# Per-token stage: the value products of four small chunks on GpSimd, maxima and reciprocal used later; causal stage: row split moved

## The diff under test

The value products of the four smallest chunks (256 or 512 elements per partition) run on GpSimd in place of VectorE, two chunks behind its shifts; since GpSimd takes them from SBUF, VectorE copies the last eight value rows of both halves out of PSUM once a tile. The scans stand one chunk later, their turning two (behind the first reciprocal, in the same step of ScalarE), the second `finish`, the projection and the residual two. The scratch of `maxima` is the PSUM bank of the sums in place of the bank of the keys. In the causal stage the split stands before the tenth mask, and two more of the maxima that belong to the job after the next are taken early.

```diff
--- before.py
+++ after.py
@@ -321,7 +321,7 @@
         U, G = len(units), len(groups)
         STEPS = 4 * G
         ST_SLOTS, ST_BANK, O_BANK, ITEM_BANK = 3, 0, 3, 4
-        EARLY, EARLY_ROWS, TURN_ITEM, PAD_ITEM = 5, 3, 6, 8
+        EARLY, EARLY_ROWS, TURN_ITEM, PAD_ITEM = 7, 5, 6, 8
         DIAGONAL = [at for at, (half, sbk) in enumerate(groups) if sbk * P >= 512 * half]
         masked = sem("masked", len(DIAGONAL))
         ready = sem("ready")
@@ -409,11 +409,11 @@
             split(0)
             for n in range(JOBS):
                 for at in DIAGONAL:
+                    if at == 9 and n + 1 < JOBS:
+                        split(n + 1)
                     mask(n, at)
                     if at == 2 and n >= 1:
                         combine(n - 1)
-                    if at == 9 and n + 1 < JOBS:
-                        split(n + 1)
             combine(JOBS - 1)
             pool.wait_ge(out_step.sem, out_step.at(JOBS - 1, 2))
 
@@ -867,6 +867,10 @@
     for j in range(0, FIRST // 2, ROWS):
         CH += [(1, j, FIRST - j), (1, FIRST - ROWS - j, ROWS + j)]
     N = len(CH)
+    ON_POOL = [c for c in range(N) if CH[c][2] <= 2 * ROWS]
+    POOL_LAG, VALUES_AT = 2, 1
+    pool_evs = lambda c: sum(1 for d in ON_POOL if d <= c)
+    dve_evs = lambda c: c + 1 - pool_evs(c)
     BEGIN = (0, 16)
     AHEAD = 4
     P_SLOTS, EV_SLOTS = 8, 4
@@ -874,9 +878,9 @@
     Q_BANK, T_BANK, V_BANK, ACC_BANK = 0, 1, 2, 4
     HALF = HID // 2
     INVERT0_AT, INVERT1_AT = 20, 4
-    FINISH0_AT, FINISH1_AT, PROJECT_AT, RESIDUAL_AT = 19, 3, 4, 6
-    XT_AT, KEY_AT, KEY_TAKEN_AT = 5, (7, 9), (10, 12)
-    HJ_AT, SCAN_AT, TURN_BACK_AT = (13, 15), (14, 16), 18
+    FINISH0_AT, FINISH1_AT, PROJECT_AT, RESIDUAL_AT = 19, 5, 6, 8
+    XT_AT, KEY_AT, KEY_TAKEN_AT = 5, (9, 11), (12, 14)
+    HJ_AT, SCAN_AT, TURN_BACK_AT = (14, 16), (15, 17), 20
     Q1_AT, Q0_AT, V1_AT, V0_AT = 11, 19, 16, 23
     with ExitStack() as ctx:
         sb = lambda n, s, d=F32: ctx.enter_context(nc.sbuf_tensor("b_" + n, s, d))
@@ -893,6 +897,7 @@
         rden = sb("rden", [P, 2, HALF])
         oT = sb("oT", [P, 2, HALF])
 
+        last_values = sb("last_values", [P, 2, 2 * ROWS, H])
         p_ring = sb("p_ring", [P, P_SLOTS, ROWS * FIRST * H])
         ev_ring = sb("ev_ring", [P, EV_SLOTS, ROWS * FIRST * H])
         xn = p_ring[:, 0].rearrange("p (n d) -> p n d", n=TILES)
@@ -918,7 +923,9 @@
         product = sem("product", N)
         shifted = sem("shifted", N)
         exp_done = sem("exp_done", N)
-        ev_done = sem("ev_done", N)
+        ev_done = sem("ev_done", N - len(ON_POOL))
+        ev_done_pool = sem("ev_done_pool", len(ON_POOL))
+        last_values_ready = sem("last_values_ready", 2)
         p_summed = sem("p_summed", N)
         ev_summed = sem("ev_summed", N)
         invert_step = sem("invert_step", 4)
@@ -963,7 +970,11 @@
                 half, j0, n = CH[c]
                 if c >= P_SLOTS or not first:
                     dve.wait_ge(p_summed.sem, p_summed.at(it, c - P_SLOTS + 1))
-                    dve.wait_ge(ev_done.sem, ev_done.at(it, c - P_SLOTS + 1))
+                    freed = (it, c - P_SLOTS) if c >= P_SLOTS else (it - 1, c - P_SLOTS + N)
+                    if freed[1] in ON_POOL:
+                        dve.wait_ge(ev_done_pool.sem, ev_done_pool.at(freed[0], pool_evs(freed[1])))
+                    else:
+                        dve.wait_ge(ev_done.sem, ev_done.at(freed[0], dve_evs(freed[1])))
                 if c == 0:
                     dve.wait_ge(key_taken.sem, key_taken.at(it, 2))
                 nc.vector.tensor_tensor(chunk(p_ring, c), over_rows(ps[:, Q_BANK], c),
@@ -978,15 +989,13 @@
                 nc.vector.tensor_tensor_scan(kmin[:, cols], k["reset_min"][:, 0:HALF], ps[:, T_BANK], 0.0,
                                              ALU.max, ALU.min).then_inc(scan_done.sem, 1)
 
-            def maxima(it, half, last=False):
+            def maxima(it, half):
 
                 q = ps[:, Q_BANK].rearrange("p (i h) -> p i h", h=H)
-                t = ps[:, T_BANK].rearrange("p (i h) -> p i h", h=H)
+                t = ps[:, ACC_BANK + 2 * half + 1].rearrange("p (i h) -> p i h", h=H)
                 at = lambda r: r[:, half * FIRST:(half + 1) * FIRST, :]
                 dve.wait_ge(q_psum.sem, q_psum.at(it, half + 1))
                 dve.wait_ge(turned_back.sem, turned_back.at(it, 2))
-                if half == 1 and not last:
-                    dve.wait_ge(key_taken.sem, key_taken.at(it + 1, 2))
                 nc.vector.tensor_tensor(m[:, half], q, at(kmaxr), ALU.mult).then_inc(m_step.sem, 1)
                 nc.vector.tensor_tensor(t, q, at(kminr), ALU.mult).then_inc(m_step.sem, 1)
                 dve.wait_ge(m_step.sem, m_step.at(it, 3 * half + 2))
@@ -997,6 +1006,14 @@
                 dve.wait_ge(invert_step.sem, invert_step.at(it, 2 * half + 2))
                 dve.wait_ge(ev_summed.sem, ev_summed.at(it, 16 if half == 0 else N))
                 nc.vector.tensor_tensor(oT[:, half], ps[:, ACC_BANK + 2 * half], rden[:, half], ALU.mult).then_inc(finished.sem, 1)
+
+            def take_last_values(it, first):
+
+                if not first:
+                    dve.wait_ge(ev_done_pool.sem, ev_done_pool.at(it, 0))
+                for back, end in enumerate((C, FIRST)):
+                    nc.vector.tensor_copy(last_values[:, back].rearrange("p j h -> p (j h)"),
+                                          ps[:, V_BANK + end // C, HALF - 2 * ROWS * H:HALF]).then_inc(last_values_ready.sem, 1)
 
             def residual(it):
                 dve.wait_ge(o_psum.sem, o_psum.at(it, 1))
@@ -1011,13 +1028,15 @@
                         multiply(*coming, first and c + AHEAD < N)
                     if c == 0:
                         dve.wait_ge(v_psum.sem, v_psum.at(it, 2))
-                    dve.wait_ge(exp_done.sem, exp_done.at(it, c + 1))
-                    if c >= EV_SLOTS or not first:
-                        dve.wait_ge(ev_summed.sem, ev_summed.at(it, c - EV_SLOTS + 1))
-                    nc.vector.tensor_tensor(chunk(ev_ring, c), chunk(p_ring, c), over_queries(values(c), c),
-                                            ALU.mult).then_inc(ev_done.sem, 1)
+                        take_last_values(it, first)
+                    if c not in ON_POOL:
+                        dve.wait_ge(exp_done.sem, exp_done.at(it, c + 1))
+                        if c >= EV_SLOTS or not first:
+                            dve.wait_ge(ev_summed.sem, ev_summed.at(it, c - EV_SLOTS + 1))
+                        nc.vector.tensor_tensor(chunk(ev_ring, c), chunk(p_ring, c), over_queries(values(c), c),
+                                                ALU.mult).then_inc(ev_done.sem, 1)
                     if begins:
-                        maxima(coming[0], BEGIN.index(coming[2]), last)
+                        maxima(coming[0], BEGIN.index(coming[2]))
                         multiply(*coming, first and c + AHEAD < N)
                     if not first and c == FINISH1_AT:
                         finish(it - 1, 1)
@@ -1059,9 +1078,27 @@
                 nc.gpsimd.tensor_tensor(pc, pc, over_rows(m[:, half].rearrange("p i h -> p (i h)"), c),
                                         ALU.subtract).then_inc(shifted.sem, 1)
 
+            def weigh(it, c, first):
+
+                half, j0, n = CH[c]
+                back = 0 if half == 0 else 1
+                at = C - 2 * ROWS if half == 0 else FIRST - 2 * ROWS
+                pool.wait_ge(last_values_ready.sem, last_values_ready.at(it, 2))
+                pool.wait_ge(exp_done.sem, exp_done.at(it, c + 1))
+                if c >= EV_SLOTS or not first:
+                    pool.wait_ge(ev_summed.sem, ev_summed.at(it, c - EV_SLOTS + 1))
+                nc.gpsimd.tensor_tensor(chunk(ev_ring, c), chunk(p_ring, c),
+                                        over_queries(last_values[:, back, j0 - at:j0 - at + ROWS, :], c),
+                                        ALU.mult).then_inc(ev_done_pool.sem, 1)
+
             def tile(it, buf, first, last):
                 for c in range(N):
                     shift(it, c)
+                    if c - POOL_LAG in ON_POOL:
+                        weigh(it, c - POOL_LAG, first)
+                for c in range(N - POOL_LAG, N):
+                    if c in ON_POOL:
+                        weigh(it, c, first)
 
             pool.wait_ge(stat_step.sem, 5)
             nc.gpsimd.tensor_tensor(st[:, 3, :], st[:, 2, :], k["pw"][:, 0:TILES], ALU.pow).then_inc(rstd_ready.sem, 1)
@@ -1187,17 +1224,21 @@
                         queries(it, buf, 1)
                     if not last and c in HJ_AT:
                         if c == HJ_AT[0]:
-                            pe.wait_ge(m_step.sem, m_step.at(it, 6))
+                            pe.wait_ge(key_taken.sem, key_taken.at(it + 1, 2))
                         keys_by_head(it + 1, 1 - buf, HJ_AT.index(c))
                     if not last and c == V1_AT:
```

(10 more changed lines are left out.)

## What the kernel has to compute

```python
x = x + attn_a(layernorm(x))   # causal differential attention, 2 x 1024 tokens
x = x + ffn(layernorm(x))
x = x + attn_b(layernorm(x))   # per-token attention, below
x = x + ffn(layernorm(x))

def attn_b(x):                 # H, C = 16, 64
    Q = (x @ Wq + bq).reshape(b, s, H, C) / sqrt(C)
    K = (x @ Wk + bk).reshape(b, s, H, C)
    V = (x @ Wv + bv).reshape(b, s, H, C)
    scores = einsum('bshq,bshk->bshqk', Q, K)   # 64 x 64 per token and head
    scores = where(triu(ones((C, C)), 1), -inf, scores)
    w = softmax(scores)
    return einsum('bshqk,bshk->bshq', w, V).reshape(b, s, H * C) @ Wo + bo
```

## Baseline

| what | before |
|---|---|
| time, median of 3 | 2248.83 us |
| the profiled execution, its time and span | 2247.19 us, 2245.5 us |
| busy: TensorE / VectorE / ScalarE / GpSimd | 84% / 84% / 49% / 63% |
| one per-token tile: turning (L1083) first at 1245.3 and sixth at 1708.1 us, / 5 | 92.6 us |
| 91 us of the stage (1400 to 1491): VectorE / GpSimd / ScalarE / TensorE busy | 84.17 / 76.87 / 44.45 / 78.27 us |
| value product or score product of 2048 elements per partition | 2.28 us |
| mean exponential of a chunk (L1097) | 1.41 us |
| the three operations of `maxima`, mean | 0.68, 0.69, 0.69 us |
| causal stage: VectorE waits for the added rows (L580 for L462) | 19.8 us in 14 |

### Profiler output for the unedited kernel

One profiled execution on the slowest core, in us unless ns is written; L12 is line 12 of the kernel. 1 busy time (PEld: TensorE's weight loads), 2 busy tenths in 40 slices (PEclk: granted clock), 3 DMA queues, 4 the chain that ended last, 5 costly groups with the idle time before them and its releaser, 6 DMA issues. The chain is left out here.

```text
span 2245.5 us, 35597 instructions
## 1 busy us (share of the span) xinstructions
PE 1893.1 (84%) x14176; PEld 1405.2 (63%) x14226; DVE 1888.0 (84%) x1607; ACT 1106.6 (49%) x1448; POOL 1415.5 (63%) x661
## 2 busy tenths in 40 slices
PE   2899999999565978889889898888888989889886
PEld 1344444443253767767778787776777777777785
DVE  6877888777345989989899899998999989999884
ACT  2366666666412454454545544445544555444540
POOL 5122222222113987978879788797897987979871
PEclk8899999999866999999999999999999989999996
DMA  3300000000000000000000000000000000000000
GB/s 96 61 7 6 8 8 8 5 5 1 1 0 0 1 1 1 1 2 1 1 2 1 1 1 2 1 1 2 1 1 2 1 1 1 2 1 1 1 1 19
DMA packets 10981, 14.46 MB, mean 6 GB/s; under 512 B 4656, under 2 KB 7632, under 8 KB 10672
## 3 DMA queue, kind: packets, MB, share of 16 engines
q1 hardware_dynamic: 9264, 11.31, 2.1%
q10 hardware_dynamic: 1536, 0.63, 0.1%
HBM read 4.57 MB, written 1.05 MB: 3 GB/s over the span
## 5 line engine op out<-in xcount | busy, mean ns | idle before, releaser
L1059 POOL TENSOR_TENSOR b_p_ring<-b_p_ring,b_m 128x2048 f32<-128x2048 f32 (+7 forms) x384 | 1251.4, 3300 | 244.3 <-DVE b_p_ring L969 243.0
L1097 ACT ACTIVATE b_p_ring<-b_p_ring 128x2048 f32<-128x2048 f32 (+7 forms) x384 | 532.3, 1411 | 654.1 <-POOL b_p_ring L1059 652.5
L1160 PE MATMUL b_ps<-k_ident,b_ev_ring 128*128 128x128 f32 (+6 forms) x4608 | 606.5, 283 | 162.9 <-DVE b_ev_ring L1017 157.5
L1160 PEld LDWEIGHTS b_ps<-k_ident,b_ev_ring 128*128 128x128 f32 (+6 forms) x4608 | 510.0, 139 | 237.2 <-DVE b_ev_ring L1017 211.2
L1017 DVE TENSOR_TENSOR b_ev_ring<-b_p_ring,b_ps 128x2048 f32<-128x2048 f32 (+7 forms) x384 | 634.1, 1655 | 5.7 <-PE b_ps L1126 4.0
L969 DVE TENSOR_TENSOR b_p_ring<-b_ps,b_key 128x2048 f32<-128x2048 f32 (+7 forms) x384 | 634.4, 1660 | 0.0
L1160 PE MATMUL b_ps<-k_ident,b_p_ring 128*128 128x128 f32 (+6 forms) x4608 | 588.0, 279 | 18.3 <-ACT b_p_ring L1097 12.6
L1160 PEld LDWEIGHTS b_ps<-k_ident,b_p_ring 128*128 128x128 f32 (+6 forms) x4608 | 521.9, 138 | 28.5 <-ACT b_p_ring L1097 12.9
L547 ACT ACTIVATE a_ex<-a_ps 128x512 f32<-128x512 f32 (+3 forms) x768 | 333.0, 497 | 200.5 <-PE a_ps L492 191.0
L564 DVE TENSOR_REDUCE a_negm<-a_ps 128x1 f32<-128x768 f32 (+7 forms) x384 | 353.3, 953 | 75.6 <-PE a_ps L453 72.7
L384 POOL TENSOR_SCALAR_AFFINE_SELECT a_ex<-a_ex 128x512 f32<-128x512 f32 x128 | 81.6, 638 | 372.6 <-ACT a_ex L547 371.1
(11 more groups left out here) (163 smaller groups left out, 1076.8 us busy)
## 6 DMA issues: line engine op xcount, KB each, us to landing
rk_of_group<-rows_k SPq DMA_DIRECT2D x96, 32.0 KB, 2.0
rq<-rows_q SPq DMA_DIRECT2D x42, 64.0 KB, 2.4
k_wqkv<-in_wqkv SPq DMA_DIRECT2D x1, 2048.0 KB, 8.5
out<-x_all SPq DMA_DIRECT2D x4, 256.0 KB, 2.4
k_wo<-in_wo SPq DMA_DIRECT2D x1, 512.0 KB, 9.3
rq<-rows_q SPq DMA_DIRECT2D x12, 32.0 KB, 1.9
k_w_attn<-in_w_attn ACTq DMA_DIRECT2D x1, 192.0 KB, 2.8
k_reset_max<-in_reset_max ACTq DMA_DIRECT2D x1, 128.0 KB, 4.8
```

The costliest lines, as they stand in the source:

```text
L1059: nc.gpsimd.tensor_tensor(pc, pc, over_rows(m[:, half].rearrange("p i h -> p (i h)"), c), ALU.subtract).then_inc(shifted.sem, 1)
L1097: nc.scalar.activation(pc, pc, ACT.Exp).then_inc(exp_done.sem, 1)
L1160: last = nc.tensor.matmul(ps[0:width, bank, b // IB * P:(b // IB + 1) * P], rows[:, r, b:hi].rearrange("p i h -> p (i h)"), k["ident"][:], ...
```

## On the chip

The kernel now needs 3.5% less time.

The changed kernel takes 2169.28 us (2168.35 to 2172.22, four runs) against 2248.93 us (2248.59 to 2249.05, four runs): ratio 0.9648, 95% interval 0.9632 to 0.9665. The profiled execution of the changed kernel took 2172.22 us, its span is 2170.5 us.

What follows compares the result with a forecast made beforehand. The prediction took a loop of about 87.3 us per tile through GpSimd, ScalarE and VectorE as the bound: 78 us less over 15 tiles and 8 us in the causal stage, giving 2163 us, 2130 to 2200 in 8 of 10.

Steps and rivals of the forecast that it cites:

- The new bound: Per-token stage: a loop through GpSimd's shifts, exponential, reciprocal, turning, maxima and first product paces the tile at about 87.3 us.
- the 8 us of waits and shed work per tile: Per-token stage: both reciprocal waits of VectorE, some 6.7 us per tile, go, with about 1.4 us net work shed.
- The shed work: Per-token stage: VectorE sheds four value products, 2.2 us per tile, gains two copies; about 1.4 us net, 84.6 left.
- 5.2 us off 15 tiles: Per-token stage: with the loop as bound, each tile gets 5.2 us shorter, 78 us over 15 tiles.
- 8 us off the causal stage: Causal stage: the earlier split spares at most about 1.3 us of wait in each of 15 jobs; taken as 8 us.
- The slower way: Per-token stage: GpSimd's idle 244 us cannot be refilled, moved products add 3.4 us per tile, 55 us, 2303 us; slower 0.05.

## Review

### Why the prediction was right

**The main cause.** The kernel became faster because VectorE no longer waits twice a tile for ScalarE's reciprocal of the sums (107.9 us of wait before, 22.2 after), and that came from the places in program order, not from the work that left VectorE. With the moves kept and all value products put back on VectorE, the kernel took 2137.81 us, and VectorE was busy 85.13 of 85.20 us. With ScalarE's turning of the scanned keys alone then put back ahead of the reciprocal it took 2210.40 us; with the second `finish`, the product with the reciprocal, put back two chunks, and the projection and the residual with it, 2184.66 us. In each case the wait that returned, 4.5 or 3.3 us in each of 15 tiles, is 68 or 50 us, close to the 72.6 and 46.9 us that were lost. Each of the two places is thus needed; what the other PSUM bank for the scratch of `maxima` and the later keys and scans do by themselves is not shown.

**The new bound.** The prediction held that the 8 us of waits and shed work per tile would not come whole, since a loop through GpSimd, ScalarE and VectorE would then take 87.3 us a tile. The changed tile measured 87.27 us, and its parts came as summed: 73.6 us on GpSimd from the tile's first shift to its twenty-first (forecast 73.4), exponential 1.5 (1.5), reciprocal 3.7 (3.9), turning 4.0 (4.1), the next tile's maxima 1.9 (2.0), its first product 2.5 (2.3). That this loop paces the tile, and not VectorE with its 84.06 us of work, was shown by 1.25 us of extra work on GpSimd: inside the loop the kernel took 2189.24 us, behind it 2167.55 us, against 2169.28 us without.

**The shed work.** That VectorE sheds about 1.4 us net was well sized (84.6 us of work forecast, 84.06 busy; the two copies took 0.28 us each in place of at most 0.4, so the net is 1.6 us), but it bought nothing. With the old places and the products on GpSimd the kernel took 2249.80 us against 2246.74 us: what VectorE shed stood ahead of its waits and lengthened them, in one tile from 3.56 and 2.93 to 4.47 and 4.51 us. With the new places the products on GpSimd lengthen the loop by 0.7 + 1.3 + 0.7 us, and the kernel without them, at 2137.81 us, is about 30 us faster. The prediction counted them into the loop, but did not draw the conclusion that this part of the change costs time.

**The size of the sum.** The prediction took 5.2 us off 15 tiles, 78 us, and 8 us off the causal stage. Its own terms give 87.2 us for the loop and 84.5 us of work left on VectorE, where it writes 87.3 and 84.6, and 92.6 - 87.3 is 5.3; such tenths move the forecast by 3 us at most. In the two profiled executions 14 tiles lost 92.60 - 87.31 = 5.29 us each, 74.0 us. The first tile, which has no second `finish` of a tile before it, went from 86.65 to 87.22 us. The last tile and what follows it took 155.0 in place of 150.7 us. The stages ahead of the per-token stage, the causal one among them, lost 5.9 us. Together 74.0 - 0.6 - 4.4 + 5.9 = 74.9 us, the 75.0 us between the spans. By the medians it is 79.65 us, since the profiled execution of after was 2.9 us slower than its median and that of before 1.7 us faster than its own.

**The causal stage.** Its term was taken as 8 us, a guess below a bound of about 20 us (1.3 us in each of 15 jobs), and measured 5.9; that it came close is luck. VectorE's wait for the added rows fell from 22.0 to 5.1 us, close to the bound, but VectorE's waits for the scores of the row maxima, which the prediction left out, grew from 71.4 to 86.8 us. TensorE was busy 441 of the 470 us from 90 to 560 us before and 447 after: it had little idle time to give. Whether the earlier split or the additional early maxima made the wait fall is not shown.

**The slower way.** The prediction's way to a slower kernel supposed that GpSimd's idle time could not be refilled and the moved products would add 3.4 us per tile, 55 us in all. GpSimd's idle time ahead of its shifts, in which it waits for VectorE's score products, fell from 244.3 to 114.7 us while 65.8 us of products came in, so it was refilled. The products did lengthen the loop, by 2.7 us, but the loop with them is still 5.3 us shorter than the tile of before.

### What to carry to other kernels

With in-order engines that hand a tile around, add up the circle from a tile's first instruction to the next tile's first, through every engine that it passes; it can be longer than the busiest engine's work, and then moving work off that engine onto one in the circle costs time. Look first for a wait that a different place in program order removes: here one constant was worth 72.6 us, while the moved products cost about 30. Test a suspected circle by putting the same small piece of extra work once inside and once outside it.

### What the runs showed of the hardware

A value product of 256 elements per partition takes 0.75 us on GpSimd (mean in the changed kernel) and 0.41 on VectorE (in the kernel before), one of 512 takes 1.30 against 0.68 us, 1.8 and 1.9 times as long. The Trainium skill (GPSIMD Engine Reference, Elementwise — side-by-side cycle accounting) gives 1.96 times for an addition of two inputs of 2048 elements. The traces agree: the ratio is hardly smaller at these sizes.

Each reciprocal by logarithm and exponential brings two table loads of 1.28 us, 2.56 us of the 87.27 us circle. The Trainium skill (ScalarE: Activation LUTs, What ACT_TABLE_LOAD costs) gives 1283 ns for the load, as the trace has it, and about 1380 ns of drain besides. That drain is not in these rows: the load begins 0.03 us after the exponential's end and the logarithm 0.01 us after the load's. The measurement decides. The Trainium skill (ScalarE: Activation LUTs, Table sets: the hidden batching unit) names a set that holds both functions; no run here shows what that would do to the circle.
